# Inverse roots of two layer norms in ScalarE's logarithm and exponential, and a clamp handed from VectorE to GpSimd

**Profiler page.** The page is one execution under the profiler, slowest core; times in us unless marked ns, Lnnn a source line. Parts: engine busy times, 40 slices in busy tenths (PEclk is TensorE's granted clock), DMA queues, the critical chain, the costliest instruction groups (busy, mean ns, idle before and its releaser), DMA issues.

```text
span 467.1 us, 11536 instructions
## 1 busy us (share of the span) xinstructions
PE 407.4 (87%) x3266; PEld 341.9 (73%) x3266; DVE 383.9 (82%) x1103; ACT 314.2 (67%) x829; POOL 320.7 (69%) x380
## 2 busy tenths in 40 slices
PE   3587899999989989899899766899999999999990
PEld 1265777776667667577576544699999999999990
DVE  2669899999989989989999987677777778786385
ACT  1076779888868868778798665675555555555584
POOL 4576766699979979879776455377777576666542
PEclk9999999999989989989999859899999999999996
DMA  6970000000000000000000060227443222227253
GB/s 154 230 194 24 19 11 7 19 7 20 27 12 15 24 14 14 24 14 14 26 19 20 13 206 26 73 81 263 110 110 103 72 72 74 73 72 268 84 159 114
DMA packets 33933, 33.66 MB, mean 72 GB/s; under 512 B 7036, under 2 KB 27680, under 8 KB 33744
## 3 DMA queue, kind: packets, MB, share of 16 engines
q1 hardware_dynamic: 27600, 22.39, 17.2%
q0 software_dynamic: 4320, 9.22, 5.9%
q10 hardware_dynamic: 1952, 1.32, 1.1%
HBM read 20.43 MB, written 12.48 MB: 70 GB/s over the span
## 4 chain that ended last, share of the span: by engine, by line
PE 45%; DVE 35%; ACT 11%; issue 6%; POOL 1%; ACTq 0%; DMA 0%; DVEq 0%; POOLq 0%
PE sa_ps L1606 14%; PE sa_ps L1616 7%; PE bank L1616 7%; PE bank L1537 3%; DVE rz L1153 2%; DVE wkT L907 2%; PE bank L1460 2%; DVE z L1143 2%; PE bank L1597 2%; DVE mx L1183 2%; PE bank L1461 2%; DVE z L1084 2%; DVE z L1061 2%; DVE st L1329 1%; ACT r L663 1%
## 5 line engine op out<-in xcount | busy, mean ns | idle before, releaser
L749 ACT ACTIVATE work<-sa_ps,work 128x128 f32<-128x128 f32 x284 | 80.9, 369 | 55.4 <-PE sa_ps L1606 55.4
L493 POOL DMA_INDIRECT y_dram<-work,idxr x71 | 72.2, 1016 | 38.4 <-DVE idxr L1210 25.8
L396 POOL DMA_INDIRECT xe_dram<-xrow,slot x64 | 72.0, 1125 | 22.2 <-issue 12.8
L1606 PE MATMUL sa_ps<-work 128*128 128x128 f32 x568 | 77.5, 279 | 0.0
L1606 PEld LDWEIGHTS sa_ps<-work 128*128 128x128 f32 x568 | 68.8, 191 | 0.2 <-DVE work L1217 0.2
L1616 PE MATMUL sa_ps<-w2s,work 128*128 x288 | 38.3, 276 | 1.7 <-ACT work L749 1.0
L1616 PE MATMUL bank<-w2s,work 128*128 x280 | 37.1, 275 | 0.0
L1616 PEld LDWEIGHTS sa_ps<-w2s,work 128*128 128x128 f32 x288 | 35.0, 192 | 2.1 <-issue 2.1
L1616 PEld LDWEIGHTS bank<-w2s,work 128*128 128x128 f32 x280 | 34.1, 192 | 0.0
L1537 PE MATMUL bank<-lT,low 128*128 128x256 f32 x128 | 31.9, 392 | 1.8 <-ACT lT L705 0.6
L401 POOL TENSOR_SCALAR_AFFINE_SELECT A_sb<-A_sb 128x768 f32<-128x768 f32 (+1 forms) x32 | 20.0, 649 | 19.0 <-ACT A_sb L717 18.9
(11 more groups left out here) (289 smaller groups left out, 1136.9 us busy)
## 6 DMA issues: line engine op xcount, KB each, us to landing
work<-xe_dram SPq DMA_DIRECT2D x71, 69.5 KB
work<-in_w SPq DMA_DIRECT2D x1, 2048.0 KB, 10.3
outf<-outf_dram SPq DMA_DIRECT2D x1, 2048.0 KB
xrow<-y_dram SPq DMA_DIRECT2D x4, 512.0 KB, 4.9
out<-x_sb SPq DMA_DIRECT2D x7, 256.0 KB, 2.3
y_dram<-work,idxr POOLq DMA_INDIRECT x71, 2.5
modb<-mod_dram SPq DMA_DIRECT2D x16, 64.0 KB, 3.0
xe_dram<-xrow,slot POOLq DMA_INDIRECT x64, 2.5
```

What stands on the lines that cost most here:

```text
L396: nc.gpsimd.indirect_dma_start(xe_dram, bass.IndirectOffsetOnAxis(slot[:, 4 * batch + column:4 * batch + column + 1], 0), xrow[:, tile, :] ...
L493: nc.gpsimd.indirect_dma_start(y_dram, bass.IndirectOffsetOnAxis(idxr[:, n % RING["scat"]:n % RING["scat"] + 1], 0), y[:, n % RING["scat"] ...
L749: last = nc.scalar.activation(hid[:, n % 2, c, :], up_bank[n % 2][:, c * P:(c + 1) * P], ACT.Gelu, bias=w1c[:, n % 3, FF + c:FF + c + 1])
L1606: last = mm(up_bank[n % 2][:, c * P:(c + 1) * P], w1c[:, n % 3, c * P:(c + 1) * P], xgT[:, n % 3, :], start=True, stop=True)
```

**Starting point.**

| | before |
|---|---|
| measured time, median of 3 | 472.81 us |
| the profiled execution's own time | 468.83 us |
| its span | 467.1 us |
| mean granted TensorE clock | 0.963 |
| TensorE matmul busy | 407.4 us (87%) |
| VectorE busy | 383.9 us (82%) |
| GpSimd busy | 320.7 us (69%) |
| ScalarE busy | 314.2 us (67%) |

**Reference program.**

```python
h = _layernorm(x, axis=-1) * (1 + ca) + sa          # first norm: (x - m) / sqrt(v + 1e-5)
x = x + ga * _L0_attn_ref(h, ...)                   # q, k, v, g from h
h = _layernorm(x, axis=-1) * (1 + cb) + sb          # second norm
x = x + gb * _L0_ffn_ref(h, ...)                    # router, top 2 of 8, experts, out norm

# inside the attention
on = o * jax.lax.rsqrt(jnp.mean(o * o, axis=-1, keepdims=True) + EPS) * gnorm_w
o = on * g * jax.nn.sigmoid(g)                      # sigmoid(g) = 1 / (1 + exp(-g))
```

**Change tried.** The moments of both norms lie in one tile, and ScalarE takes the roots of batch i's first norm and of batch i - 6's second norm in the same two instructions, in each iteration. GpSimd's addition and power for the first norm are gone; in their place stands the clamp of the gate's exponential, which VectorE no longer does. VectorE's moments of the first norm move ahead of those of the second. Only the last batch's second root is still a power on GpSimd.

```diff
--- before.py
+++ after.py
@@ -117,8 +117,9 @@
         ebase, early_i = sb("ebase", [1, NE]), sb("early_i", [1, NE], I32)
         first, ending = sb("first", [1, 2 * NE + 1]), sb("ending", [1, 2 * NE])
         exp_f, row_f, iota_j = sb("exp_f", [1, NA]), sb("row_f", [1, NA]), sb("iota_j", [1, NA])
-        st2, mv2, rs2 = sb("st2", [P, 4, 2, 6]), sb("mv2", [P, 4, 2, 2]), sb("rs2", [P, 4, 2])
-        ln2, ln3, ve2, ve3 = sb("ln2", [P, 2]), sb("ln3", [P, 2]), sb("ve2", [P, 2]), sb("ve3", [P, 2])
+        st2 = sb("st2", [P, 4, 2, 6])
+        mvs, roots = sb("mvs", [P, 4, 2, 2, 2]), sb("roots", [P, 4, 2, 2])
+        ln2, ln3, ve2, ve3 = sb("ln2", [P, 2, 2]), sb("ln3", [P, 2]), sb("ve2", [P, 2]), sb("ve3", [P, 2])
         ss3, rs3 = sb("ss3", [P, 4, 2]), sb("rs3", [P, 4, 2])
         sq, rs, onT1, onT = sb("sq", [P, T]), sb("rs", [P, T]), sb("onT1", [P, T]), sb("onT", [P, 2, T])
         gate = sb("gate", [P, 4, T])
@@ -141,7 +142,7 @@
         lT = sb("lT", [P, 2, T])
         g_sb, eg = sb("g_sb", [P, 2, T]), sb("eg", [P, 2, T])
         wkT = sb("wkT", [P, 2, 2, T])
-        st1, mv1, ve1, rs1 = sb("st1", [P, 4, 2, 6]), sb("mv1", [P, 4, 2, 2]), sb("ve1", [P, 2]), sb("rs1", [P, 4, 2])
+        st1 = sb("st1", [P, 4, 2, 6])
         r0 = sb("r0", [P, 4, T])
         wk_tok = sb("wk_tok", [P, 2, 2, H * M])
         z = sb("z", [P, 2, 4, T])
@@ -187,10 +188,10 @@
         nmr = sb("nmr", [P, 2, GROUP])
 
         names = """ld_x0 ld_x ld_qk ld_w ld_c ld_wmod ld_rows ld_ffn ld_b2 set_pool set_dve set_zero low2_ld ld_w1 vec_tp vec_rdy silu_e silu_rdy mod_mm mod_rdy mod_st modb_ld0 modb_ld1 modb_ld2 modb_ld3
-            mv1_rdy ve1_rdy rstd1_rdy xn_rdy xT_tp hT_rdy qk_mm ropemul_rdy q_rdy k_rdy v_mm v_rdy glt_mm lT_rdy eg_rdy egc_rdy sigln_rdy sig_rdy gate_rdy
+            mv1_rdy xn_rdy xT_tp hT_rdy qk_mm ropemul_rdy q_rdy k_rdy v_mm v_rdy glt_mm lT_rdy eg_rdy egc_rdy sigln_rdy sig_rdy gate_rdy
             skv_mm wkexp_rdy wexp_rdy wkclip_rdy clip_rdy wkT_tp wk_tok_rdy zk_rdy zv_rdy lnz_rdy r0_rdy rz_rdy
             s_mm s3_copied s_copied s_masked lg_mm lg2_rdy lgtok_tp lgsub_rdy pexp_rdy sum_rdy ssq_rdy pT_tp px_rdy a_first a_mm a_copied a_masked
-            oT_mm sq_rdy ms_mm rsln_rdy rs_rdy t1_rdy on_rdy wob_rdy out_mm x1_rdy mv2_rdy rs2ln_rdy late_ve_rdy rs2_rdy xn2_rdy xn2T_tp h2T_rdy h3_mm h3_rdy sq3_rdy rs3ln_rdy rs3_rdy xrow_rdy
+            oT_mm sq_rdy ms_mm rsln_rdy rs_rdy t1_rdy on_rdy wob_rdy out_mm x1_rdy mv2_rdy rootsln_rdy late_ve_rdy roots_rdy xn2_rdy xn2T_tp h2T_rdy h3_mm h3_rdy sq3_rdy rs3ln_rdy rs3_rdy xrow_rdy
             set_route pad_fill pad_st endrow_rdy oh_rdy code_rdy rank_mm slot_rdy xs_early xs_late table_rdy rb_mm rb_rdy dve_chain
             f_ld f_st f_s0 f_s pw_rdy f_fin outb_rdy
             idxr_rdy gath0 gath1 gath2 gath3 gath4 gath5 tile_tp xgT_rdy w1c_rdy up_mm hid_rdy down_mm y_rdy
@@ -208,6 +209,18 @@
 
             eng.wait_ge(S["vec_tp"], 1)
             need(eng, name, batch)
+
+        def moments(batch, norm):
+
+            return mvs[:, (batch + 6 * norm) % 4, norm]
+
+        def rooted(batch, norm):
+
+            return roots[:, (batch + 6 * norm) % 4, norm]
+
+        def need_roots(eng, batch, norm):
+
+            eng.wait_ge(S["roots_rdy"], batch + 6 * norm + 1)
 
         def live(batch):
 
@@ -426,12 +439,10 @@
                     wide = psum[:, b % 2].unsqueeze(2).broadcast_to([P, 2 * H, HD])
                     nc.gpsimd.tensor_tensor(ssq[:, b % 3].rearrange("p (g c) -> p g c", c=HD), wide, wide, ALU.mult).then_inc(S["ssq_rdy"], 1)
 
-                b = i - 1
-                if live(b):
-                    need(pool, "mv1_rdy", b)
-                    nc.gpsimd.tensor_scalar(ve1[:], mv1[:, b % 4, :, 1], EPS, None, ALU.add).then_inc(S["ve1_rdy"], 1)
-                    need_apart(pool, "ve1_rdy", b)
-                    nc.gpsimd.tensor_tensor(rs1[:, b % 4], ve1[:], halves[:], ALU.pow).then_inc(S["rstd1_rdy"], 1)
+                b = i - 4
+                if live(b):
+                    need(pool, "eg_rdy", b)
+                    nc.gpsimd.tensor_scalar(eg[:, b % 2, :], eg[:, b % 2, :], 1e18, 0.0, ALU.min, ALU.max).then_inc(S["egc_rdy"], 1)
 
                 b = i - 4
                 if live(b):
@@ -478,9 +489,9 @@
 
                 b = i - 1
                 if live(b):
-                    need_apart(pool, "rstd1_rdy", b)
+                    need_roots(pool, b, 0)
                     for tile in range(2):
-                        last = nc.gpsimd.tensor_scalar(xn[:, b % 2, tile, :], x_sb[:, 2 * b + tile, :], mv1[:, b % 4, tile, 0:1], rs1[:, b % 4, tile:tile + 1],
+                        last = nc.gpsimd.tensor_scalar(xn[:, b % 2, tile, :], x_sb[:, 2 * b + tile, :], moments(b, 0)[:, tile, 0:1], rooted(b, 0)[:, tile:tile + 1],
                                                        ALU.subtract, ALU.mult)
                     last.then_inc(S["xn_rdy"], 1)
 
@@ -514,9 +525,9 @@
             scatter(b, 2)
             b = 15
             need(pool, "mv2_rdy", b)
-            nc.gpsimd.tensor_scalar(ve2[:], mv2[:, b % 4, :, 1], EPS, None, ALU.add).then_inc(S["late_ve_rdy"], 1)
+            nc.gpsimd.tensor_scalar(ve2[:], moments(b, 1)[:, :, 1], EPS, None, ALU.add).then_inc(S["late_ve_rdy"], 1)
             pool.wait_ge(S["late_ve_rdy"], 1)
-            nc.gpsimd.tensor_tensor(rs2[:, b % 4], ve2[:], halves[:], ALU.pow).then_inc(S["rs2_rdy"], 1)
+            nc.gpsimd.tensor_tensor(rooted(b, 1), ve2[:], halves[:], ALU.pow).then_inc(S["roots_rdy"], 1)
             store(0)
             store(1)
             b = 12
@@ -704,12 +715,16 @@
                     need(act, "glt_mm", b)
                     nc.scalar.copy(lT[0:2 * LOW, b % 2, :], b3[0:2 * LOW, T:2 * T]).then_inc(S["lT_rdy"], 1)
 
-                b = i - 6
-                if live(b):
-                    need(act, "mv2_rdy", b)
-                    nc.scalar.activation(ln2[:], mv2[:, b % 4, :, 1], ACT.Ln, bias=eps_col).then_inc(S["rs2ln_rdy"], 1)
-                    need(act, "rs2ln_rdy", b)
-                    nc.scalar.activation(rs2[:, b % 4], ln2[:], ACT.Exp, scale=-0.5).then_inc(S["rs2_rdy"], 1)
+                norms = slice(0 if live(i) else 1, 2 if live(i - 6) else 1)
+                if i == 0:
+                    act.wait_ge(S["set_dve"], 1)
+                else:
+                    act.wait_ge(S["roots_rdy"], i)
+                need(act, "mv1_rdy", i)
+                need(act, "mv2_rdy", i - 6)
+                nc.scalar.activation(ln2[:, norms], mvs[:, i % 4, norms, :, 1], ACT.Ln, bias=eps_col).then_inc(S["rootsln_rdy"], 1)
+                act.wait_ge(S["rootsln_rdy"], i + 1)
+                nc.scalar.activation(roots[:, i % 4, norms], ln2[:, norms], ACT.Exp, scale=-0.5).then_inc(S["roots_rdy"], 1)
 
                 b = i - 5
                 if live(b):
@@ -1113,11 +1128,6 @@
                     nc.vector.scalar_tensor_tensor(out=Px[:, b % 2, :, :], in0=b6[:].rearrange("p (c n) -> p c n", c=2), scalar=-1.0,
                                                    in1=rz[:, b % 2, 2:4, :], op0=ALU.mult, op1=ALU.mult).then_inc(S["px_rdy"], 1)
 
-                b = i - 4
-                if live(b):
-                    need(dve, "eg_rdy", b)
-                    nc.vector.tensor_scalar(eg[:, b % 2, :], eg[:, b % 2, :], 1e18, 0.0, ALU.min, ALU.max).then_inc(S["egc_rdy"], 1)
-
                 b = i - 6
                 if live(b):
                     need(dve, "out_mm", b)
@@ -1142,10 +1152,15 @@
                     need(dve, "r0_rdy", b)
                     newton[b] = mark(nc.vector.tensor_tensor(z[:, b % 2, :, :], z[:, b % 2, :, :], r0[:], ALU.mult))
 
+                b = i
+                if live(b):
+                    dve.wait_ge(S["dve_chain"], sums1[b])
+                    ln_moments(st1[:, b % 4], moments(b, 0)).then_inc(S["mv1_rdy"], 1)
+
                 b = i - 6
                 if live(b):
                     dve.wait_ge(S["dve_chain"], sums2[b])
-                    ln_moments(st2[:, b % 4], mv2[:, b % 4]).then_inc(S["mv2_rdy"], 1)
+                    ln_moments(st2[:, b % 4], moments(b, 1)).then_inc(S["mv2_rdy"], 1)
 
                 b = i - 4
                 if live(b):
@@ -1164,13 +1179,8 @@
 
                 b = i - 6
                 if live(b):
-                    need(dve, "rs2_rdy", b)
-                    normalize([xn2[:, b % 2, t, :] for t in range(2)], [x_tile(b, 0), x_tile(b, 1)], mv2[:, b % 4], rs2[:, b % 4]).then_inc(S["xn2_rdy"], 1)
-
-                b = i
-                if live(b):
-                    dve.wait_ge(S["dve_chain"], sums1[b])
-                    ln_moments(st1[:, b % 4], mv1[:, b % 4]).then_inc(S["mv1_rdy"], 1)
+                    need_roots(dve, b, 1)
+                    normalize([xn2[:, b % 2, t, :] for t in range(2)], [x_tile(b, 0), x_tile(b, 1)], moments(b, 1), rooted(b, 1)).then_inc(S["xn2_rdy"], 1)
 
                 b = i - 7
                 if group_ending(b) is not None:
```

**Estimate beforehand.** In the first 280 us VectorE was taken as the fullest engine, with the chain of waits running through it in about half of the iterations. 4.15 + 0.6 - 1.5, about 3.2 us, goes: 469.6 us, range 466.0 to 473.2.

**Effect.** Run time went up by 1.1%.

The changed kernel takes 477.77 us (median of 4 runs, 473.77 to 478.44) beside 472.12 us for the kernel before on the same chip: a ratio of 1.0112 with a 95% interval from 1.0074 to 1.0151. It is slower by 5.65 us, where 3.2 us less was forecast.

A forecast was written before the change was run, and what follows sets the result against it.

The forecast's parts named there:

- The clamp leaves the chain, 4.15 us, and VectorE gives back about 1.5 us.: Pipeline: eight of sixteen VectorE clamps leave the chain, 4.15 us gained; 1.5 us lost to longer clips and scans beside GpSimd.
- GpSimd is not on the chain in the steady state.: Pipeline's steady state: GpSimd can take the clamp off the chain of waits, its input being ready far ahead.
- The clamp costs GpSimd 0.96 to 1.9 us.: Pipeline, per batch: GpSimd's added 128x256 clamp, sized from its xn row of 0.96 us for half as many elements.
- ScalarE's pair ends 0.6 us sooner at the start.: Very start: ScalarE's logarithm and exponential replace GpSimd's addition and power on the chain, ending about 0.6 us sooner.
- the clamp on GpSimd lengthens VectorE's scans: Pipeline, every iteration: scans grow by more than the 0.54 us removed, 16 times about 0.2 us net, 476 us; slower: 0.12.

**Why the prediction was wrong.**

**The main cause.** The kernel took 477.77 us instead of 472.12 us, and two causes are shown. The larger share of the loss, 3.75 us, is made at the very end: with sixteen VectorE instructions fewer, a gap of 0.39 us in VectorE's stream falls right ahead of a small product of the output norm, GpSimd's addition gets in ahead of it, and from there on each product is held for about 1.27 us instead of 0.16. Sixteen idle memsets at the start of VectorE's program, which shift the stream back, brought the changed kernel from 477.70 to 473.95 us. The other is that the expected gain did not arrive: the time that VectorE saves in the pipeline is spent behind GpSimd's mask of the attention matrix A. With that mask put ahead of a scatter (an indirect DMA that GpSimd issues) instead of behind it, the changed kernel took 467.93 us, 4.2 us less than the kernel before; the kernel before, which waits for this mask too, was not run with it moved. Between 2.0 and 2.7 us of the loss is placed only in part (below).

**"The clamp leaves the chain, 4.15 us, and VectorE gives back about 1.5 us."** This step failed. The clamp did leave, and the product rz became 0.40 us shorter as well, but the routing's comparison onehot went from 0.77 to 1.72 us: it ends 0.1 us after the mask of A in both kernels. In the iterations without routing it is the clip of wkT, one of the attention's exponentials, that ends 0.3 to 0.4 us after that mask. Two iterations take 34.07 us against 33.97. Nothing was left of the gain, where only about a third was taken off for VectorE's slower work.

**"GpSimd is not on the chain in the steady state."** This is the reading behind that failure. GpSimd is hardly named in the chain of waits, because a VectorE instruction that it holds up shows as a longer VectorE instruction. The profile of the kernel before had the sign: one onehot, behind the end of the mask, took 0.22 us (at 94.76 us), the next five, beside it, 0.73 to 0.90 us. GpSimd's order decides it: the time freed by the power turned into waiting for ScalarE ahead of the mask of the scores (12.5 us before, 24.9 us after, over the whole run), and the mask of A behind the scatters came no sooner. The Trainium skill, page "SBUF — State Buffer", section "Who interferes with whom", states that a VectorE instruction with two SBUF inputs and a GpSimd instruction that reads SBUF exclude each other for a whole instruction, whichever issues first. The trace agrees that VectorE waits for the whole mask: onehot took 0.47 us where the mask had started 0.85 us ahead of it, and ended 0.1 us behind it there too. It does not bear out that the first to issue goes first: where onehot took 1.72 us it had started 0.40 us ahead of the mask, while the scatter was being issued, and still ended behind the mask. That the scatter's issue held it as well is likely and was not tested by itself.

**"The clamp costs GpSimd 0.96 to 1.9 us."** A wrong size: it took 0.45 us in the steady state (0.51 us over the whole run). A row of half as many elements, but with two operands per partition, was no lower bound.

**"ScalarE's pair ends 0.6 us sooner at the start."** Right in kind and near in size: the first normalised tile was begun 0.50 us sooner. The lead had grown to 1.1 us at 95 us, and one iteration took it back: GpSimd, free of the power, began its mask of the scores 0.07 us ahead of VectorE's product onT (100.37 and 100.44 us), and onT took 1.31 us instead of 0.39. At a clock of 1.00 this iteration took 17.3 us in all four executions with the clamp on GpSimd and the mask of A behind the scatter, and 15.8 to 15.9 us in the three with the clamp on VectorE.

**The rival, "the clamp on GpSimd lengthens VectorE's scans".** The direction came true, and the time it gave, 476 us, is near by luck, for the mechanism did not come true: the scans beside the clamp took 0.685 us in the mean after and 0.691 us before.

**What was not seen at all** is that code after the pipeline, without any edit, can run in two forms. No term of the sum stood for it.

**What stays open.** With the memsets the changed kernel is still 0.64% (0.37 to 0.92) above the kernel before, about 2.7 us; without additions on GpSimd at the end in either kernel it was 2.0 us. With the clamp on VectorE and the roots on ScalarE it was level, 1.0005, so the clamp's move is likely to hold it. The iteration that lost the lead is one place where it shows. By the pipeline's end the traces no longer tell: the last subtraction of the softmax maxima starts at 282.7 to 283.8 us in four executions with the clamp on GpSimd, and at 282.0 and 283.4 us in two with the order of before. Only one execution of each run is traced, and they vary by as much as is left open: from the first matmul of the experts to the copy of the last tile's weights, four took 136.2 to 136.7 us and four 138.9 to 139.1, and the same changed kernel, traced twice, is in both groups. What makes an execution take the longer form is open.

**What to carry to other kernels.**

A gain on one of two engines that exclude each other is worth only as much as the other engine's order lets through, so look at what ends together with the instructions that grew, and reorder the engine that holds them first. When a run gets slower, compare also the stages that the edit does not touch: a fixed gap in an instruction stream can move to a place where two engines race by 0.05 us. Idle instructions that restore the length of the stream are a cheap test for that.

**What was not expected of the hardware.**

- A product of 512 elements takes 0.16 us alone and 1.26 to 1.27 us beside GpSimd's addition, and the order repeats itself: in the good form it starts 0.05 us ahead of the addition (450.12 against 450.17 us), in the bad one 0.01 to 0.02 us behind it (457.30 against 457.29 us).
- The gap of 0.38 to 0.39 us that no wait in the profile accounts for sat ahead of the same instruction in three executions of kernels with sixteen VectorE instructions fewer, at 454.0, 451.2 and 446.9 us, and at none of the eight products in the three kernels with the length of before and this addition on GpSimd. An addition in the expert loop has such a gap, 0.42 to 0.46 us, in all four executions that have sixteen VectorE instructions fewer up to there, and in none of the other four. The Trainium skill, page "Runtime: NRT & Kernel Launch", section "Instruction fetch mechanics", says that the stream is refilled in blocks of 256 instructions and that a crossing is mostly hidden. A visible crossing would fit, but no run here shows the fetch itself.
- A clamp of 128x256 elements takes GpSimd 0.45 us, less than the power of 128x2 elements that it replaced, 1.05 us.
